# Scores of three heads as fp32r products on x's high and low part and a signed high part, with the vectors' size moved into the tanh's scale

**Profiler page.** How to read it: one execution, slowest core, us unless ns; L and a number is a source line. 1 busy time by engine, 2 the same in 40 slices (tenths; PEclk the granted TensorE clock), 3 DMA queues, 4 the chain that set the end, 5 groups by cost and what they waited for, 6 DMA issues and landing times.

```text
span 2430.9 us, 49988 instructions
## 1 busy us (share of the span) xinstructions
PE 2389.4 (98%) x15308; PEld 2075.0 (85%) x15308; DVE 1883.5 (77%) x4439; ACT 1501.8 (62%) x4776; POOL 1033.8 (43%) x835
## 2 busy tenths in 40 slices
PE   8999999999999999999999999999999999999996
PEld 6898888888888898888988888888898988988885
DVE  6778778778777787777877777877778778788777
ACT  4674847648376483855748557484674847648374
POOL 5461633616245162451615426154361633616331
PEclk9999999999999999999999999999999999999998
DMA  6022121321113120221201212112122121221100
GB/s 228 10 96 78 36 70 71 96 79 46 60 71 105 70 76 30 88 87 71 88 35 71 87 71 96 56 54 75 71 96 78 36 70 71 96 79 43 63 37 35
DMA packets 51333, 174.70 MB, mean 72 GB/s; under 512 B 5024, under 2 KB 5152, under 8 KB 47008
## 3 DMA queue, kind: packets, MB, share of 16 engines
q1 hardware_dynamic: 51104, 171.65, 20.1%
HBM read 138.08 MB, written 33.55 MB: 71 GB/s over the span
## 4 chain that ended last, share of the span: by engine, by line
PE 55%; issue 21%; POOL 18%; ACT 4%; DVE 2%; POOLq 1%; DMA 0%; ACTq 0%; SPq 0%; DVEq 0%
PE bank L402 10%; PE bank L404 10%; PE bank L403 10%; POOL e_buf L1130 8%; PE bank L413 7%; PE bank L424 7%; POOL c_part L1115 3%; POOL c_part L1080 3%; PE bank L446 3%; POOL yr L1135 3%; PE bank L568 2%; PE bank L494 2%; ACT e_buf L808 2%; PE bank L627 1%; ACT c_part L868 1%
## 5 line engine op out<-in xcount | busy, mean ns | idle before, releaser
L880 ACT ACTIVATE e_buf<-bank,qmin 128x64 f32<-128x64 f32 x1024 | 310.6, 326 | 147.9 <-DVE e_buf L1451 146.7
L1130 POOL TENSOR_TENSOR e_buf<-e_buf,qrden 128x512 f32<-128x512 f32 x256 | 268.8, 1053 | 225.7 <-DVE qrden L1466 220.2
L402 PE MATMUL bank<-m_part,t_part 128*128 128x256 f32 x1024 | 311.3, 304 | 4.1 <-DVE t_part L1475 1.5
L402 PE MATMUL bank<-ct_part,t_part 128*128 128x256 f32 x1024 | 307.8, 301 | 1.2
L403 PE MATMUL bank<-ct_part,t_part 128*128 128x256 f32 x1024 | 289.0, 282 | 0.0
L404 PE MATMUL bank<-ct_part,t_part 128*128 128x256 f32 x1024 | 289.0, 282 | 0.0
L403 PE MATMUL bank<-m_part,t_part 128*128 128x256 f32 x1024 | 288.9, 282 | 0.0
L404 PE MATMUL bank<-m_part,t_part 128*128 128x256 f32 x1024 | 288.5, 282 | 0.0
L1324 DVE TENSOR_TENSOR t_part<-bank,t_part 128x512 fp32r<-128x512 f32 x256 | 173.7, 689 | 127.7 <-ACT t_part L819 125.5
L1125 POOL TENSOR_TENSOR rstd<-ve,minus_half 128x2 f32<-128x2 f32 x47 | 32.5, 691 | 516.6 <-DVE ve L1365 513.9
L819 ACT ACTIVATE t_part<-bank 128x512 fp32r<-128x512 f32 x256 | 149.7, 598 | 163.6 <-PE bank L404 138.2
(11 more groups left out here) (171 smaller groups left out, 7083.9 us busy)
## 6 DMA issues: line engine op xcount, KB each, us to landing
xt_buf<-in_xt SPq DMA_DIRECT2D x64, 512.0 KB, 5.9
xa<-in_x SPq DMA_DIRECT2D x64, 512.0 KB, 4.9
raw<-in_ctxt SPq DMA_DIRECT2D x64, 512.0 KB, 3.5
raw<-in_ctx SPq DMA_DIRECT2D x62, 512.0 KB, 5.0
out<-x SPq DMA_DIRECT2D x31, 1024.0 KB, 3.9
x<-in_ctx SPq DMA_DIRECT2D x2, 512.0 KB, 7.6
x<-in_bt SPq DMA_DIRECT2D x1, 1024.0 KB, 8.7
out<-x SPq DMA_DIRECT2D x2, 512.0 KB, 3.1
```

The costliest lines, as they stand in the source:

```text
L402: mm(dst, stat(HI), mov(HI), start=first, stop=False)
L880: one = activation(e_buf[:, o + h * LD:o + (h + 1) * LD], bank("q", s)[:, h * LD:(h + 1) * LD], ACT.Exp, bias=qmin[:, s % 2, h:h + 1], sca ...
L1130: tt(v, v, qrden[:, n % 2, :].unsqueeze(2).to_broadcast([P, LH, LD]), ALU.mult).then_inc(q_norm, 1)
```

**Old kernel.**

| | before |
|---|---|
| timed, median of 3 | 2432.19 us (2431.95 to 2434.53) |
| profiled execution, its own time | 2432.66 us |
| its span in the profile | 2430.9 us |
| TensorE, products | 2389.4 us busy, 98% |
| TensorE, weight loads | 2075.0 us, 85% |
| VectorE | 1883.5 us, 77% |
| ScalarE | 1501.8 us, 62% |
| GpSimd | 1033.8 us, 43% |

**Task.**

```python
scale = HD ** (-0.5)                  # H = 4 heads, HD = 512
q_bind = _ste_sign(bv_q)              # per head: mean(|w|) * sign(w)
k_bind = _ste_sign(bv_k)
xh = x.reshape(B, T, H, HD)
Q = xh * q_bind
K = xh * k_bind
V = xh * v_bind
scores = jnp.einsum('bthd,bshd->bhts', Q, K) * scale
attn = jnp.where(causal, jax.nn.sigmoid(scores * 4.0), 0.0)
out = jnp.einsum('bhts,bshd->bthd', attn, V)
# x = layernorm(x + out), then cross attention (keys, context, queries) and experts
```

**Change tried.** For heads 1 to 3, ScalarE rounds the turned x to fp32r (`xs` HI), GpSimd subtracts to get the low part (`xs` LO), and VectorE multiplies the high part by a dcol that is now only the sign (`xds`). The scores are the sum of three fp32r products for each block where there was one fp32 product. Head 0 keeps its fp32 product, its scaled x now in half of the `xv` buffer. The size of the vectors, the product of both alphas, goes into the scale of the tanh. The scaling for head 1 moves from the query stage to the head stage of VectorE, and the value scaling of head 1 (`xv_make(i, 1)`) moves behind the ctxt splits on GpSimd.

```diff
+        xs = sb("xs", [P, 2, DT_, T], F32R)
+        xds = sb("xds", [P, DT_, T], F32R)
+        xd0 = xv[:, 1, :, :].rearrange("p c d -> p (c d)").rearrange("p (a t) -> p a t", a=DT_)
...
             def qk(i, h):
                 free(i, "qk", h)
                 dst = bank("qk", h)
+                if h > 0:
+                    pe.wait_ge(xt_lo, i * (H - 1) + h)
                 for dt in range(DT_):
                     if dt % 2 == 0:
                         pe.wait_ge(xd_made, i * 8 + 2 * h + dt // 2 + 1)
                     for s in range(CT_):
-                        last = mm(dst[:, s * T:T + s * P], xt_buf[:, h % 2, dt, s * P:(s + 1) * P],
-                                  xd[:, h % 2, dt, s * P:T], start=dt == 0 and s == 0, stop=dt == DT_ - 1,
-                                  skip_group_check=True)
+                        out_cols, own, seen = slice(s * T, T + s * P), slice(s * P, (s + 1) * P), slice(s * P, T)
+                        first, end = dt == 0 and s == 0, dt == DT_ - 1
+                        if h == 0:
+                            last = mm(dst[:, out_cols], xt_buf[:, 0, dt, own], xd0[:, dt, seen], start=first,
+                                      stop=end, skip_group_check=True)
+                        else:
+                            mm(dst[:, out_cols], xs[:, HI, dt, own], xds[:, dt, seen], start=first, stop=False,
+                               skip_group_check=True)
+                            mm(dst[:, out_cols], xds[:, dt, own], xs[:, LO, dt, seen], start=False, stop=False,
+                               skip_group_check=True)
+                            last = mm(dst[:, out_cols], xs[:, LO, dt, own], xds[:, dt, seen], start=False,
+                                      stop=end, skip_group_check=True)
...
-                           scale=2.0 * HD ** -0.5).then_inc(bank_free[bank_of("qk", h)], 1)
+                           scale=qk_scale[:, h:h + 1]).then_inc(bank_free[bank_of("qk", h)], 1)
+
+            def xt_split_hi(i, h):
+                act.wait_ge(*xt_arrived(i, h))
+                activation(xs[:, HI, :, :], xt_buf[:, h % 2, :, :], ACT.Copy).then_inc(xt_hi, 1)
...
                 ct_split_hi(i, 0)
                 if ffn:
+                    xt_split_hi(i, 1)
                     for j in range(3, 5):
                         x2t_hi_parts(i, j)
...
                 tanh(i, 1)
                 et_hi_parts(i, 0, 2)
+                xt_split_hi(i, 2)
                 et_hi_parts(i, 0, 3)
...
                 tanh(i, 2)
+                xt_split_hi(i, 3)
                 et_hi_parts(i, 1, 2)
...
+            def xt_split_lo(i, h):
+                pool.wait_ge(xt_hi, i * (H - 1) + h)
+                tt(xs[:, LO, :, :], xt_buf[:, h % 2, :, :], xs[:, HI, :, :].bitcast(F32),
+                   ALU.subtract).then_inc(xt_lo, 1)
...
+                    if h == 1:
+                        pool.wait_ge(*full(i, "qk", 0))
...
                 if ffn:
                     root(i - 1, 1)
-                    xv_make(i, 1)
+                xt_split_lo(i, 1)
                 for c in range(1, CH):
                     ct_split_lo(i, c)
-                for h in (2, 3) if ffn else (1, 2, 3):
-                    xv_make(i, h)
+                xv_make(i, 1)
+                xt_split_lo(i, 2)
+                xv_make(i, 2)
+                xv_make(i, 3)
+                xt_split_lo(i, 3)
...
+                link(v.tensor_tensor(dcol[:], cols_tmp[:, 0, :], cols_tmp[:, 1, :], ALU.mult))
+                link(v.tensor_scalar(qk_scale[:], alpha[:, 0, :], 2.0 * HD ** -0.5, None, ALU.mult))
+                link(v.tensor_tensor(qk_scale[:], qk_scale[:], alpha[:, 1, :], ALU.mult))
...
             def xd_make(i, h, halves=range(2)):
 
-                dve.wait_ge(*xt_arrived(i, h))
+                if h == 0:
+                    dve.wait_ge(*xt_arrived(i, 0))
+                    src, dst = xt_buf[:, 0, :, :], xd0
+                else:
+                    dve.wait_ge(xt_hi, i * (H - 1) + h)
+                    src, dst = xs[:, HI, :, :].bitcast(F32), xds
                 for half in halves:
                     for dt in (2 * half, 2 * half + 1):
                         col = h * DT_ + dt
-                        last = v.tensor_scalar(xd[:, h % 2, dt, :], xt_buf[:, h % 2, dt, :], dcol[:, col:col + 1],
-                                               None, ALU.mult)
+                        last = v.tensor_scalar(dst[:, dt, :], src[:, dt, :], dcol[:, col:col + 1], None, ALU.mult)
                     last.then_inc(xd_made, 1)
...
             def linear(i, nxt):
-                ahead = {7: lambda: xd_make(nxt, 0, [0]), 8: lambda: xd_make(nxt, 0, [1]),
-                         9: lambda: xd_make(nxt, 1, [0]), 12: lambda: xd_make(nxt, 1, [1])}
+                ahead = {7: lambda: xd_make(nxt, 0, [0]), 9: lambda: xd_make(nxt, 0, [1])}
...
                 if not ffn:
                     probs(i, 0)
+                xd_make(i, 1)
                 key_min(i, 0, 3)
...
-                xd_make(0, 1)
```

More of the change, by code:

```diff
@@ L122, in build @@
         dcol = sb("dcol", [P, NT_])
+        qk_scale = sb("qk_scale", [P, H])
         bo8 = sb("bo8", [P, T])
@@ L138, in build @@
         xt_buf = sb("xt_buf", [P, 2, DT_, T])
-        xd = sb("xd", [P, 2, DT_, T])
+        xs = sb("xs", [P, 2, DT_, T], F32R)
+        xds = sb("xds", [P, DT_, T], F32R)
         prob = sb("prob", [P, 2, 3, P])
@@ L217, in build @@
         xt_loaded = [sem(f"xt_loaded{k}") for k in range(2)]
-        xd_made = sem("xd_made")
+        xd_made, xt_hi, xt_lo = sem("xd_made"), sem("xt_hi"), sem("xt_lo")
         prob_ready = sem("prob_ready")
@@ L957, in heads @@
                     tanh(0, 0)
+                    xt_split_hi(0, 1)
                 if ffn:
@@ L1230, in alpha_and_dcol @@
                 dve.sem_inc(bound, 1)
-                link(v.tensor_tensor(dcol[:], cols[:, 0, :], cols[:, 1, :], ALU.mult))
             def wk_split():
```

**Predicted.** TensorE, busy 98% of the span, was taken as the bound. Score products +8 us, head 1's scaling up to 5 us and 1 to 3 us possibly back made net about +8: 2440 us, range 2428 to 2456.

**Effect.** Change in run time: +6.0%.

The changed kernel takes 2578.27 us (median of 4 runs, 2575.06 to 2580.11) against 2432.07 us for the kernel before on the same chip: ratio 1.0597, 95% interval 1.0579 to 1.0616. It is 146 us slower, some 9.7 us in each of 15 passes; the forecast was 2440 us, 2428 to 2456.

What follows compares the result with a forecast made beforehand.

Steps and rivals of the forecast that it cites:

- they have room: ScalarE and GpSimd: each split adds about 1.05 and 2.4 us, 48 times each; GpSimd 43% busy, several us to spare.
- The price of the products: Score products of heads 1 to 3 on TensorE: about 2.78 us each against 2.62, +8 us in all.
- the estimate for the load: TensorE's 128-column weight load: 109 ns, hidden by products of 256 columns but not those of 128.
- half as long as 256: Score products with the weight load hidden: 2.15 us each, 0.47 us less, 2410 us; chance of faster 0.17.
- fp32's rate: fp32r products of 128 columns at 0.22 us each: 4.1 us a score product, about 2500 us; no separate chance.
- The key exponentials: Head 1's scaling before VectorE's last key maximum delays them some 1.5 us: 0 to 0.3 us a batch, up to 5.
- The 1 to 3 us that the query stage was to give back: VectorE's query stage: head 1's four scalings leave it, which may give 1 to 3 us back.

**Why the prediction was wrong.**

The forecast was 2440 us for a kernel that took 2578. It priced what the change does to TensorE's own work, and that price held. The step that failed is the one on the other engines: "they have room", so their new work was put at nothing but up to 0.3 us a batch. The runs showed two waits of TensorE for VectorE in its place, 3.7 us and 2.3 us a batch, and with the slower clock behind them they are some 125 of the 146 us.

**The main cause: GpSimd holds VectorE's small steps.** The prediction argued that the other engines have room: GpSimd 43% busy, its splits for the second and third head ready several us before their products need them. Both are so: no product of these two heads waits for a split. The step from there to "it costs nothing" failed. The value scaling of head 1, the new split of head 2 and the value scaling of head 2 (2.5, 2.4 and 2.5 us) now run together, on into VectorE's gating, where the kernel before had one value scaling. Part of this is the new split, part the value scaling of head 1, which the change moved behind the ctxt splits; which of the two would do alone was not tried. Three tiny steps on two SBUF tensors there wait until GpSimd's instruction ends: 2.25, 1.16 and 1.21 us in place of 0.1 to 0.2. VectorE works in order, so the mask of head 0's context matrix, for which TensorE had hardly waited before (0.9 us in one wait over the whole run), comes 4 us late. TensorE stands idle for 3.7 us in each of 15 batches, and its clock then runs at half for 3.4 or 6.8 us: behind the wait 512 columns take 0.43 us in place of 0.23. Set beside the same products of the kernel that has neither wait, those behind the wait take 1.5 to 3.1 us longer, 2.2 in the mean, so that the wait costs some 6 us a batch, 90 us in all.

With only GpSimd's work put off until that mask was done, the changed kernel took 2500.9 us instead of 2578.3, with the idle time gone. These 77 us are the 90 less some 14, because the clock now fell behind the other wait instead. With only three products whose result nobody reads put on GpSimd in the same place, the kernel before took 2525.6 us instead of 2433.6.

The Trainium skill, page "SBUF — State Buffer", section "SBUF: two separate sides", calls the port pair that these two engines share an "exclusive lock": of a VectorE instruction with two SBUF inputs and a GpSimd instruction that reads SBUF, the one that starts first has it until it ends, and the other waits. The trace agrees: the held steps end with GpSimd's instructions to within 0.1 us. The profile before had a sign of it that was not read: a subtraction of 8 columns (`gdif`) with a mean of 926 ns beside neighbours of 170. In batch 15 it ended at 2274.4 us, with GpSimd's one value scaling of then:

```profile
L1390 DVE TENSOR_TENSOR gdif<-md,gmax 128x8 f32<-128x8 f32 x16 | 14.8, 926 | 0.6
```

**The second cause: where VectorE's loop lies in its code.** The prediction did not think of it. Behind each of 14 back branches VectorE stands still for 2.4 us, where it was 0.24 us in the kernel before, and TensorE waits 2.3 us for the mask of head 3. Four one-column memsets ahead of the loop of the kernel before brought the same stop and 44 us (2477.3 against 2433.6 us); 64 of them in the changed kernel with GpSimd's work put off took it away again (2455.0 against 2500.9 us). The code loads go with it: 157 packets on the instruction queue in the three traced kernels that have the stop, 86 or 87 in the three that don't. The changed kernel has four more VectorE instructions up to its first back branch (its 576th instruction in the trace, where it was the 572nd, register and branch instructions counted), and a shift by four alone was enough in the kernel before. That the stop is code being loaded is read from these packets. The Trainium skill, page "Runtime: NRT & Kernel Launch", section "Instruction fetch mechanics", says that a taken branch to code outside of what is held forces a fetch before the engine can go on; the stops and the 71 more packets that come with them agree. Why the target has to be fetched from the one place and not from the other stays open.

**The price of the products: right.** An fp32 score product took 2.62 us; the 24 fp32r products that replace it were priced at 2.78 us, on the argument that those of 128 columns could not be shorter than their weight load, estimated at 109 ns. TensorE's timeline of the changed kernel has them (128 columns, then 256):

```profile
2432.15 0.22 PE L424 MATMUL bank<-xds,xs 128*128 128x128 f32 x1
2432.21 0.27 PE L426 MATMUL bank<-xs,xds 128*128 128x128 f32 x1
2432.32 0.27 PE L428 MATMUL bank<-xds,xs 128*128 128x128 f32 x1
2432.43 0.34 PE L424 MATMUL bank<-xds,xs 128*128 128x256 f32 x1
2432.60 0.28 PE L426 MATMUL bank<-xs,xds 128*128 128x256 f32 x1
2432.72 0.28 PE L428 MATMUL bank<-xds,xs 128*128 128x256 f32 x1
2432.84 0.22 PE L424 MATMUL bank<-xds,xs 128*128 128x128 f32 x1
```

From 2432.15 to 2432.84 us a block of six takes 0.69 us: three of 256 columns at 0.12 and three of 128 at 0.11. Only the split between neighbours is odd (0.06 and 0.17 us where the width changes). The 0.11 us agree with the estimate for the load; no run shows that it is the load that sets them. A score product is 0.12 to 0.16 us longer than before, 0.44 us a batch for three, some 7 us in all against the 8 forecast. Neither of the two other outcomes that were named came true: 128 columns were not half as long as 256 (2410 us), nor did they run at fp32's rate (2500 us).

**The key exponentials: right kind, wrong place.** The scaling of head 1 in front of the last key maximum was to delay the exponentials by 1.5 us and to cost up to 0.3 us a batch at the fourth context chunk. They come 0.9 us later (its four pieces overlap and take 1.14 us together). The cost is 0.4 us a batch, about 6 us, and falls ahead of the score product of head 1: TensorE turns there a small result (`mid_transpose`, L548 before and L562 now) that ScalarE copies behind the four exponentials. Before, then changed:

```profile
2263.86 1.04 PE L446 MATMUL bank<-ident,e_buf 128*128 128x128 f32 x8
2264.74 0.29 PE L548 MATMUL bank<-ident,ybuf 68*128 68x68 f32 x2
...
2404.30 1.04 PE L460 MATMUL bank<-ident,e_buf 128*128 128x128 f32 x8
2405.49 0.33 PE L562 MATMUL bank<-ident,ybuf 68*128 68x68 f32 x2 [0.16 <-ACT ybuf L866]
```

From the first turned keys to it were 0.88 us and are 1.19, and 0.1 us more goes before the score product starts. The 1 to 3 us that the query stage was to give back did not show: in the kernel with both waits away its stretches are as long as before to 0.1 us.

**The sum.** The kernel with both waits away takes 2455.0 us, 21 more than the 2433.6 us of the kernel before: products 7, the later exponentials 6, and some 8 in the first batch, 4.5 of them one wait of TensorE for the first key exponentials (the 64 memsets, 1.9 us of VectorE, lie there too). The changed kernel is 146 us above the kernel before on its own chip, so another 125: 90 for the wait that GpSimd causes, and 35 for the one behind the back branch (34 idle, 1 at the slower clock). Measured by taking them away one after the other, the same two are 77 to 80 and 45 to 46 us, since the slower clock moves from the one wait to the other. The rest alone was what the prediction had summed; that its 2455 us lie within 2428 to 2456 is partly luck, since the 8 us of the first batch stood in no term.

**What to carry to other kernels.**

Ask of new work on GpSimd not only when its result is needed, but which VectorE instructions on two SBUF tensors run meanwhile and who waits behind them: each can be held for a whole GpSimd instruction, and an engine at 43% can still cost 77 us here. If a loop kernel changes by tens of us for no reason in its work, compare the code packets of the page and the time behind each back branch before believing in the change; a few instructions of padding tell. A wait of 2 to 4 us on TensorE should be priced with the half clock that may follow: 1.1 us more behind waits of 2.3 us where the clock fell, 2.2 us in the mean behind those of 3.7.

**What the runs showed of the hardware.**

Four memsets of 59 ns ahead of a loop brought a stop of VectorE of 2.4 us behind each of its 14 back branches, with 71 more packets of code loaded, and cost 44 us; 64 of them in another kernel took such stops away and gained 46. GpSimd's instruction holds a VectorE product of 16 columns for up to 2.25 us, until it ends. TensorE's clock fell to half at idle times of 2.3 us in some passes and not in others: in 1 of 14 in the changed kernel, in all 14 once the wait of 3.7 us was gone, in 9 of 14 in the kernel before with four memsets. So taking one wait away can make the next one dearer: the second wait cost 46 us alone, more than the 32 us that it idles.
